# Full-array products in two runs per step, sums over former chunks one step later, and the scaling of the projection split between GpSimd and VectorE

**Profile.** The page is one execution under the profiler, slowest core; times in us unless marked ns, Lnnn a source line. Parts: engine busy times, 40 slices in busy tenths (PEclk is TensorE's granted clock), DMA queues, the critical chain, the costliest instruction groups (busy, mean ns, idle before and its releaser), DMA issues.

```text
span 261.4 us, 13782 instructions
## 1 busy us (share of the span) xinstructions
PE 238.5 (91%) x5750; PEld 185.3 (71%) x5750; DVE 189.5 (72%) x847; ACT 165.8 (63%) x469; POOL 168.3 (64%) x317
## 2 busy tenths in 40 slices
PE   4798989999989999999999999999999999999710
PEld 1545768778767787878878787877878878787610
DVE  2568656677777797688769778877877977777581
ACT  2334636776766776677677767767766776776531
POOL 7034303429749668877976787796687679765654
PEclk9999999999999999999999999999999999999975
DMA  5900112011122223122212312321231232013022
GB/s 149 268 11 29 42 46 64 13 55 51 48 63 63 66 70 90 52 62 78 78 53 64 90 54 53 85 80 43 70 90 38 79 80 64 33 36 94 4 59 64
DMA packets 26307, 17.20 MB, mean 66 GB/s; under 512 B 3459, under 2 KB 25603, under 8 KB 26245
## 3 DMA queue, kind: packets, MB, share of 16 engines
q1 hardware_dynamic: 25828, 16.12, 21.7%
q10 hardware_dynamic: 416, 0.20, 0.3%
HBM read 6.47 MB, written 4.72 MB: 43 GB/s over the span
## 4 chain that ended last, share of the span: by engine, by line
PE 88%; DVE 3%; POOL 3%; DMA 2%; issue 1%; SPq 1%; ACT 1%; POOLq 0%; DVEq 0%; ACTq 0%
PE bankVS L355 14%; PE bankN L412 12%; PE bankX L493 8%; PE bankX L489 8%; PE bankVS L481 6%; PE bankN L396 6%; PE bankVS L461 6%; PE bankST L432 5%; PE bankX L515 5%; PE bankVS L449 3%; PE bankX L470 3%; PE bankVS L360 3%; DMA wts<-in_weights 2%; PE bankVS L458 1%; PE bankVS L299 1%
## 5 line engine op out<-in xcount | busy, mean ns | idle before, releaser
L594 ACT ACTIVATE A<-bankVS 128x512 f32<-128x512 f32 x72 | 43.0, 597 | 23.6 <-PE bankVS L360 23.6
L927 POOL TENSOR_TENSOR rr<-ms,minus_half 128x3 f32<-128x3 f32 x24 | 21.2, 885 | 50.7 <-DVE ms L783 50.6
L412 PEld LDWEIGHTS bankN<-vp,A 64*64 64x64 f32 x2304 | 45.2, 134 | 5.8 <-issue 1.6
L412 PE MATMUL bankN<-vp,A 64*64 64x17 f32 x2304 | 47.4, 205 | 1.2 <-issue 1.2
L355 PE MATMUL bankVS<-qbd,k 64*64 64x256 f32 x576 | 47.5, 397 | 0.2 <-ACT A L594 0.2
L954 POOL TENSOR_TENSOR rn<-ve,minus_half 128x3 f32<-128x3 f32 x24 | 20.5, 853 | 26.1 <-DVE ve L737 26.1
L943 POOL TENSOR_SCALAR y<-h,sc,rn 128x128 f32<-128x128 f32 x65 | 34.1, 535 | 2.3
L959 POOL TENSOR_SCALAR xn<-h,rn 128x128 f32<-128x128 f32 x72 | 32.5, 464 | 2.5
L748 DVE TENSOR_TENSOR S<-bankST,cst 128x136 f32<-128x136 f32 x64 | 19.0, 297 | 20.2 <-PE bankST L432 20.0
L727 DVE BATCH_NORM_STATS2 stat<-h 128x6 f32<-128x128 f32 x144 | 32.2, 279 | 0.1
L481 PEld LDWEIGHTS bankVS<-wf,xT 128*128 128x128 f32 x144 | 20.2, 190 | 6.4
(11 more groups left out here) (127 smaller groups left out, 525.5 us busy)
## 6 DMA issues: line engine op xcount, KB each, us to landing
qbd<-q SPq DMA_DIRECT2D x92, 48.0 KB, 1.9
result<-y SPq DMA_DIRECT2D x46, 96.0 KB, 2.5
h<-in_txt SPq DMA_DIRECT2D x32, 96.0 KB, 2.8
h<-in_txt SPq DMA_DIRECT2D x16, 64.0 KB, 2.4
pix<-in_patches SPq DMA_DIRECT2D x1, 512.0 KB, 6.7
h<-himg SPq DMA_DIRECT2D x7, 64.0 KB, 2.0
pix<-in_patches SPq DMA_DIRECT2D x1, 384.0 KB, 5.1
wts<-in_weights SPq DMA_DIRECT2D x1, 324.0 KB, 4.2
```

The source lines that it names most:

```text
L412: mm = pe.matmul(nd_ps[rows_of(half, hh), half, c0:c0 + W1E], A[j][tok, hh, h4, :], vp[r][tok, j, HB * hh + h4, :], start=False, stop=(h4 ...
L594: act.activation(A[j][:, :, :, :].rearrange("p b h l -> p b (h l)"), sc_ps, ACT.Relu).then_inc(s_A, 1)
```

**Old kernel.**

| what | value |
|---|---|
| time of the profiled execution, its span | 263.23 us, 261.4 us |
| busy: TensorE, VectorE, ScalarE, GpSimd | 91%, 72%, 63%, 64% |
| chain that ended last | TensorE 88%, VectorE 3%, GpSimd 3%, DMA 2% |
| mean granted TensorE clock | 0.981 |
| 60.00 to 69.26 us, one step: TensorE, VectorE, ScalarE, GpSimd busy | 9.26, 7.58, 6.54, 7.10 us |
| 246 to 262 us, after the last step: the same | 2.61, 8.56, 4.61, 8.58 us |

**Reference program.**

```python
h = concat([image_tokens(x), txt], axis=1)        # 16 x 576 x 128, fp32
# attention, on layernorm(h)
q = (elu(q) + 1) / sqrt(E);  k = elu(k) + 1        # 8 heads, E = 16
log_cum = clip(cumsum(log(0.9 + 0.1 * sigmoid(decay_logits))), -50, 50)
k_decayed = k * exp(-log_cum);  q_decayed = q * exp(log_cum)
num = q_decayed . cumsum(k_decayed (x) v);  den = q_decayed . cumsum(k_decayed) + 1e-6
out = (num / den) @ out_w.T + out_b
h = h + out * rsqrt(mean(out * out) + 1e-8) * norm_scale
# the second block adds nothing to h at these widths but its layernorm
h = h + layernorm(h)
```

**Change tried.** TensorE's order in step c becomes two runs of full-array products, (k transpose of c, v and q of c+1) and (x transpose of c+2, projection of c-2, k of c+1), where there were three: (q, v), (k), (k transpose, projection, x transpose). `inter` of a whole group is done one step later in one piece, added onto sums that `intra` has already begun; the state copies get a ring of six buffers for it. The projection and all behind it come a step later as well. Of the rms scaling, VectorE's `oc * rr * scale` and GpSimd's `h + tt` become GpSimd's `oc * scale` and VectorE's `tt * rr + h`. ScalarE squares the first tile straight from PSUM. The steps ahead of the loop and behind it are written out.

```diff
-H_RING = 2 * GROUPS
+H_RING = 3 * GROUPS
+S_RING = 2 * TILES
...
-        S = ring("S", [P, 2, SB])
+        S = [sb(f"S{i}", [P, 2, SB]) for i in range(S_RING)]
...
-        cum_ps = bankS[:, 1, HB * C:HB * C + TILES * H]
+        cum_ps = bankV[:, TILES * VD:TILES * VD + TILES * H]
...
-        oT_ps = bankVS[:, 0:2, HB * C:HB * C + TILES * C]
+        oT_ps = bankS[:, :, HB * C:HB * C + TILES * C]
...
-            def inter(g, j):
-                T = TILES * g + j
...
-                pe.wait_ge(s_open, g + 1)
-                pe.wait_ge(s_nd, T)
-                pe.wait_ge(s_S, state_copies(T))
...
+            def inter(g):
+                r = g % GROUPS
+                pe.wait_ge(s_nd, TILES * (g + 1))
+                for j in range(TILES):
...
+                    pe.wait_ge(s_S, state_copies(T))
+                    for half in (0, 1):
+                        x0 = P * j + C * half
+                        for hh in (0, 1):
+                            ch = slice(C * hh, C * hh + C)
+                            mm = pe.matmul(nd_ps[rows_of(half, hh), half, SB * j:SB * j + SB], q[r][ch, x0:x0 + C],
+                                           S[T % S_RING][ch, half, :], start=False, stop=True, skip_group_check=True)
+                mm.then_inc(s_inter, 1)
...
             for c in STEPS:
...
-                    open_sums(c); add_state(c, 0); inter(c, 0)
-                    make_q(n); make_v(n)
-                    scores(c, 1); intra(c, 0); add_state(c, 1); inter(c, 1); scores(c, 2); intra(c, 1)
-                    make_k(n)
-                    add_state(c, 2); inter(c, 2); turn(m); cumulate(n); intra(c, 2)
-                    turn_k(n); project(m); turn_x(a)
-                    scores(n, 0)
+                    turn_k(c); make_v(n); make_q(n)
+                    scores(c, 0); add_state(c, 0); inter(m); add_state(c, 1); scores(c, 1)
+                    turn_x(a); project(e, o_ps); make_k(n)
+                    scores(c, 2); open_sums(c); add_state(c, 2); intra(c, 0)
+                    cumulate(n); intra(c, 1); turn(m); intra(c, 2)
...
 # VectorE
-                    ins = dve.scalar_tensor_tensor(tt[r][:, j, :], src[:, j, :], rr[r][:, j:j + 1], scale[:, :],
-                                                   ALU.mult, ALU.mult)
+                    ins = dve.scalar_tensor_tensor(h2[r][:, j, :], tt[r][:, j, :], rr[r][:, j:j + 1],
+                                                   h[g % H_RING][:, j, :], ALU.mult, ALU.add)
...
 # GpSimd
-                    pool.tensor_tensor(h2[e % GROUPS][:, :, :], h[e % H_RING][:, :, :], tt[e % GROUPS][:, :, :],
-                                       ALU.add).then_inc(s_h2, 1)
+                pool.tensor_tensor(tt[r][:, :, :], oc[r][:, :, :], scale[:, None, :].broadcast_to([P, TILES, D]),
+                                   ALU.mult).then_inc(s_t, 1)
```

More of the change, by code:

```diff
@@ L209, in build @@
         block = ctx.enter_context(nc.Block())
-        STEPS = range(-2, N_GROUPS)
+        STEPS = range(N_GROUPS)
         NEXT_LAST, LAST = N_GROUPS - 2, N_GROUPS - 1
@@ L262, in _, with spread_q @@
             load_text(2)
-            for c in STEPS:
[L265 to L281, removed]
+            def spread_q(n):
+                sp.wait_ge(s_q, n + 1)
+                if n >= GROUPS:
+                    sp.wait_ge(s_sc, TILES * (n - 2))
+                else:
+                    sp.wait_ge(s_zero, 1)
+                x0 = P if n == 0 else 0
+                for h4 in range(HB):
+                    sp.dma_start(qbd[n % GROUPS][h4::HB, h4, x0:],
+                                 q[n % GROUPS][h4::HB, x0:]).then_inc(s_qbd[n % GROUPS], 16)
+            spread_q(0)
+            load_text(3)
+            load_image(3)
+            for c in STEPS:
+                n, t = c + 1, c + 4
+                if t < N_GROUPS:
+                    if t >= H_RING:
+                        sp.wait_ge(s_h2, t - H_RING + 1)
+                    load_text(t)
+                    if t % GROUPS == 0:
+                        load_image(t)
+                if n < N_GROUPS:
+                    spread_q(n)
                 if 0 <= c - 4:
                     store(c - 4)
-            for g in (N_GROUPS - 4, N_GROUPS - 3):
+            for g in range(N_GROUPS - 4, NEXT_LAST):
                 store(g)
@@ L466, in turn_x @@
                 pe.wait_ge(s_ln, 3 * g + 3)
-                if g > 0:
-                    pe.wait_ge(s_kt, g)
+                if g == 1:
+                    pe.wait_ge(s_kt, 1)
+                elif g > 1:
+                    pe.wait_ge(s_q, g)
                 for j in range(TILES):
@@ L497, in cumulate @@
                 pe.wait_ge(s_before, 3 * g + 3)
-                if g == 0:
-                    pe.wait_ge(s_u, 1)
+                if g == 1:
+                    pe.wait_ge(s_himg, 3)
+                elif g < GROUPS:
+                    pe.wait_ge(s_vc, g + 1)
                 else:
-                    pe.wait_ge(s_A, TILES * g)
+                    pe.wait_ge(s_oc, g - 2)
                 for half in (0, 1):
@@ L516, in turn_k @@
                 mm.then_inc(s_ktps, 1)
-            for c in STEPS:
[L519 to L524, removed]
+            turn_x(0)
+            make_q(0)
+            make_v(0)
+            make_k(0)
+            pe.wait_ge(s_parts, 2)
+            image_inner(2)
+            cumulate(0)
+            turn_k(0)
+            image_h(1)
+            turn_x(1)
+            scores(0, 0)
+            for c in STEPS:
+                n, m, a, e = c + 1, c - 1, c + 2, c - 2
+                new, ahead = n < N_GROUPS, a < N_GROUPS
+                if c > 0:
+                    turn_k(c)
                 if new:
+                    make_v(n)
                     make_q(n)
[L527 to L535, removed]
-                    make_k(n)
[L537 to L550, removed]
+                if c > 0:
+                    scores(c, 0)
+                add_state(c, 0)
+                if 0 <= m:
+                    inter(m)
+                add_state(c, 1)
+                scores(c, 1)
+                if ahead:
+                    turn_x(a)
                 if c == 0:
@@ L553, in _ @@
                     image_h(2)
-                if old:
-                    project(m)
-                if c == -1:
-                    scores(n, 0)
[L558 to L562, removed]
+                if 0 <= e:
+                    project(e, o_ps)
+                if new:
+                    make_k(n)
+                scores(c, 2)
+                open_sums(c)
+                add_state(c, 2)
+                intra(c, 0)
+                if new:
+                    cumulate(n)
+                intra(c, 1)
+                if 0 <= m:
+                    turn(m)
+                intra(c, 2)
+            inter(LAST)
+            project(NEXT_LAST, o_ps)
             turn(LAST)
-            project(LAST)
+            project(LAST, o_last)
         @block.scalar
@@ L594, in relu_scores, with square @@
                 act.activation(A[j][:, :, :, :].rearrange("p b h l -> p b (h l)"), sc_ps, ACT.Relu).then_inc(s_A, 1)
-            def square(g, src):
-                for j in range(TILES):
-                    ins = act.activation(sq[j][:, :], src[:, j, :], ACT.Square, accum_out=ss[g % GROUPS][:, j:j + 1])
-                ins.then_inc(s_osq, 1)
-            for c in STEPS:
-                n, m, a, e = c + 1, c - 1, c + 2, c - 2
-                new, cur, old, ahead = 0 <= n < N_GROUPS, 0 <= c < N_GROUPS, 0 <= m < N_GROUPS, a < N_GROUPS
-                r, mr, ar, er_ = n % GROUPS, m % GROUPS, a % GROUPS, e % GROUPS
+            def square(g, src, tiles):
+                for j in tiles:
+                    ins = act.activation(sq[j][:, :], src[:, j, :], ACT.Square, accum_out=ss[g % GROUPS][:, j:j + 1])
+                return ins
@@ new lines, in copy_turned, with decay_k, copy_ktok @@
+            def copy_turned(g):
+                act.wait_ge(s_oTps, g + 1)
+                act.activation(oT[g % GROUPS][:, :].rearrange("p (j b l) -> p b j l", j=TILES, b=2),
+                               oT_ps.rearrange("p b (j l) -> p b j l", j=TILES), ACT.Copy).then_inc(s_oT, 1)
+            def decay_k(g):
+                act.wait_ge(s_clip, g + 1)
+                act.activation(vp[g % GROUPS][:, :, :, E], cc[g % GROUPS][:, :, :], ACT.Exp, scale=-1.0).then_inc(s_dk, 1)
+            def copy_ktok(g):
+                act.wait_ge(s_ktps, g + 1)
+                act.activation(ktok[g % GROUPS][:, :, :], xqk_ps.rearrange("p (t n) -> p t n", t=TILES),
+                               ACT.Copy).then_inc(s_kt, 1)
@@ new lines, in exp_q, with exp_k, read_v @@
+            def exp_q(g):
+                act.wait_ge(s_qps, g + 1)
+                act.activation(eq[g % GROUPS][:, :], xqk_ps, ACT.Exp, bias=minus_one[:, 0:1]).then_inc(s_qe, 1)
+            def exp_k(g):
+                act.wait_ge(s_kps, g + 1)
```

(250 more changed lines are left out.)

187 lines of the change are left out of this document (44 added, 143 removed).

**Predicted.** The prediction took TensorE to bound the loop. From 263.6 us it subtracted 13.1 (0.57 us in 23 steps) and added 3.5 for new waits, giving 254 us, range 247 to 262.

**Effect.** Run time went down by 1.2%.

The changed kernel takes 260.05 us (median of 4 runs, 259.84 to 260.90) against 263.13 us (median of 4) for the kernel before on the same chip: a ratio of 0.988, with a 95% interval of 0.984 to 0.992. It is 1.2% faster, where 3.6% was forecast.

A forecast was written before the change was run, and what follows sets the result against it.

The forecast's parts named there:

- TensorE bounds the loop: In a whole step of 9.26 us, TensorE is busy 9.26 us at full clock.
- the others have slack on average: In a step of the kernel before, VectorE, ScalarE and GpSimd have 1.7 to 2.7 us of slack.
- one run of full-array products fewer saves 0.27 us per step: TensorE's order in the loop: entering a run costs about 0.19 us and leaving about 0.08, together 0.27 us per step.
- the sums over former chunks save 0.3 us when done in one piece: TensorE's sums taking 0.27, 0.32 and 0.12 us should each take 0.12 to 0.16, giving about 0.3 us per step.
- new waits cost 0.15 us per step: In the loop: bankX's uses through ScalarE and VectorE, and k product behind the copy of x; 0.15 us per step, estimated.
- the 3.5 assumed: Loss in us put on new waits in the loop, from 0.15 us per step, given as an estimate.
- The forecast's gain of 13.1: Loop gain in us: one run fewer and sums in one piece, together 0.57 us per step in 23 steps.
- the forecast's own way to a slower kernel: VectorE and ScalarE make TensorE wait 0.7 us or more per step; with longer tail 267 us; slower by over 1%: 0.10.
- the ends are even: Behind the loop one more group is unfinished, but the last group's scaling and addition are one pass; taken as even.
- the exchange between GpSimd and VectorE is off the path: In the loop, the exchange moves about equal work between the two engines and is off the path; no time counted.

**Why the kernel gained 1.2% and not the 3.6% that was forecast.**

The main cause: the new order saves TensorE about 0.6 us of work per step (0.3 us for one run of full-array products fewer, 0.3 us for the sums over former chunks in one piece), and about 0.46 us of that turns into waits for round trips through other engines, because the order now offers too little work to cover them. The largest is between the first and the second scores of a group. There the copy of the first state (VectorE, 0.31 us) and the relu of the first scores (ScalarE, 0.60 us, which empties the only score buffer) end within 0.2 us of each other. With both waits taken away the kernel took 255.90 us in place of 260.05, and a step 0.33 us less; with the wait for the state copy alone taken away it gained nothing (a ratio of 0.995 to the kernel before, where the changed kernel has 0.988), since the relu then ended last.

Point by point:

- That TensorE bounds the loop, and that the others have slack on average: right before (213.6 us busy of the 216 between 24 and 240 us), less so after (209.9 of 216). The slack in busy time did not protect it. VectorE, ScalarE and GpSimd were busy 165, 149 and 144 us of these 216, and still VectorE's copy of the state, 0.31 us, stood in the chain once per step, with ScalarE's relu ending 0.16 us behind it.
- That one run of full-array products fewer saves 0.27 us per step, 0.19 to open it and 0.08 to leave it: right in size. With the k product put alone again, the changed kernel took 265.65 us, 5.6 us or 0.3 us per ordinary step more. It divides otherwise: the k product takes 0.84 us alone and 0.68 inside a run, and the sums within the chunk behind it take 0.59 us in place of 0.43 to 0.47. The Trainium skill, page "TensorEngine Tiling (Array Packing)", section "Key Properties", says that changing the tiling mode drains the engine. The trace agrees in so far as it shows a cost at both edges, 0.16 us at the first and 0.12 to 0.16 at the second; that this cost is a drain, no run shows.
- That the sums over former chunks save 0.3 us when done in one piece: right as TensorE's work, 0.67 us per step before and 0.35 in one piece. As time of the kernel it failed. With nothing changed but these sums, the kernel before kept its time (ratio 1.001, 0.997 to 1.005), since a piece of them had stood between a relu and the next scores, and these went from 0.45 to 0.65 us. With the wait for that relu taken away too, the ratio was 0.988 (0.980 to 0.995).
- That new waits cost 0.15 us per step, the k product behind the copy of x above all: this is the step that failed. The k product waits at most 0.03 us (it takes 0.68 us, where a product of 384 columns inside a run takes 0.65). The waits lay elsewhere: 0.33 us between the scores, and 0.13 us ahead of the q product, which stands 0.78 us in the chain, mean of 18 steps, and 0.65 us when it need not wait for the copy of the turned k. Together 0.46 us per step or 10.6 us in 23 steps, in place of the 3.5 assumed. The forecast's gain of 13.1 less 10.6 is 2.5 us, and the measured difference is 3.1. The two waits were not taken away together, and the 0.13 us rest on the traces, so the 10.6 us are an estimate. The waits came to two thirds of the 0.7 us per step with which the forecast's own way to a slower kernel reckoned.
- That the ends are even: nearly. The changed kernel has lost 0.7 us by the fifth k transpose, and from the 23rd to the end it gains 1.2.
- That the exchange between GpSimd and VectorE is off the path: by the trace, yes in the loop. VectorE's pass takes 0.37 us per tile in place of 0.34, GpSimd's 1.0 us as before, and neither stands in the chain of the 18 steps from the fifth k transpose on. Neither this exchange nor ScalarE's squaring straight from PSUM was tried by itself.

The PSUM buffers limit where these waits can go; this is read from the program, and no other placement was tried. All eight banks are in use, and the scores, the states and the x, q, k products have one buffer each. The Trainium skill, page "PSUM — Partial Sum Buffer", section "PSUM bank collisions raise a hardware error", has it that two engines must not touch one bank and quadrant at once, even at other columns. No run here shows that. By that rule, a free column beside the state is no second buffer.

**What to carry to other kernels.**

When an engine is at 99% busy (here 213.6 of 216 us) and its order is changed, write down for each single buffer how long its round trip takes (product, copy, back), and count the work that the new order puts between its two uses; work that is saved or moved out of such a gap is not gained but turned into a wait. Here the relu with its handovers wanted 0.67 us of cover, the products left in the gap were 0.59, and the scores that then had to start afresh took 0.66 us in place of 0.43. Where two waits end together, taking one away shows nothing: take both before you call either harmless.

**What the runs showed of the hardware.**

A run of full 128 x 128 products among 64 x 64 ones costs 0.3 us, about 0.16 us to open it with a 384-column fp32 product (0.84 us in place of 0.68) and 0.12 to 0.16 for the first quarter products behind it (0.59 in place of 0.43 to 0.47). It opens cheaper with transposes: x's three take 0.36 us inside a run and 0.48 at its head. Quarter products that start behind a wait take longer than in a flow: the scores 0.66 us in place of 0.43, the state products 0.35 in place of 0.12 to 0.16. And a product held back by a semaphore need not show as idle time: the q product that waited stands in the chain with 0.80 us of an ordinary step, nothing of it idle, and with 0.65 when it needn't wait. A TensorE that is shown as busy for 97% of the loop (209.9 of 216 us) was still waiting.
